# A two-layer attention kernel: the second layer's chunk ends in another order, with other banks and a share for GpSimd

## What was changed

At the ends of chunks 0 and 1, VectorE empties the first bank before the next chunk's first subtraction (`low1`) instead of after it, and `sum_z`, which makes a later chunk's row sums, comes after both banks are emptied. The last chunk collects its sums in banks 6 and 7 instead of 4 and 5, and its first product waits for the last exponential in those banks. The scale row is written to DRAM in column order (4 bytes at a time), so that VectorE reads `raw`, the banks and `zrow` in plain order. In the last chunk the bias is added to the input in step 6, and at its end GpSimd adds the first half of the output while VectorE does the second.

```diff
@@ -149,6 +149,7 @@
 GROUP = TPC * WIDTHS
 LEAD = GROUP + 2
 ROWS_AT = 14
+BIASED_AT = 6
 DOUBLE = (5, 10)
 
 
@@ -167,6 +168,11 @@
 SUM_AT = 1
 SCALED_AT = {2 * PAIRS + 3: (0, 0), 2 * PAIRS + 5: (0, 1), 2 * PAIRS + 8: (1, 0), 2 * PAIRS + 10: (1, 1)}
 Z_ORDER = [0, 2, 1, 3]
+
+
+def out_bank(n):
+
+    return 4 if n < QC - 1 else 6
 
 
 def z_count(n):
@@ -274,7 +280,7 @@
         z_rows = sb("z_rows", [P, TPC], F32)
         rz = sb("rz", [P, TPC], F32)
         rzg = sb("rzg", [P, QC, TPC], F32)
-        z_dram = nc.dram_tensor("z_dram", (QC, P, TPC), F32, kind="Internal").ap()
+        z_dram = nc.dram_tensor("z_dram", (QC, TPC, P), F32, kind="Internal").ap()
 
 
         with nc.sbuf_tensor("v0s", [P, 2 * N], F32) as v0s:
@@ -398,6 +404,8 @@
         s1_lo = sem("s1_lo")
         s1_sum = sem("s1_sum")
         s1_first = sem("s1_first")
+        x_biased = sem("x_biased")
+        y_pool = sem("y_pool")
         sum_halves = sem("sum_halves")
         sum_keys = sem("sum_keys")
         late_scaled = sem("late_scaled")
@@ -462,18 +470,23 @@
             def z_over(n):
 
                 sp.wait_ge(z_scale, z_count(n))
-                sp.dma_start(z_dram[n], rzg[:, n, :]).then_inc(z_out, 16)
+                sp.dma_start(z_dram[n].rearrange("t q -> q t"), rzg[:, n, :], allow_slow_non_contiguous=True).then_inc(
+                    z_out, 16)
                 sp.wait_ge(z_out, 16 * (n + 1))
                 if n >= 2:
 
                     sp.wait_ge(y_ready, (n - 1) * CT)
                 sp.dma_start(zrow[:, n % 2, :],
-                             z_dram[n].rearrange("q t -> (q t)").partition_broadcast(P)).then_inc(z_in, 16)
+                             z_dram[n].rearrange("t q -> (t q)").partition_broadcast(P)).then_inc(z_in, 16)
 
             def store(n):
                 for k in range(CT):
-
-                    sp.wait_ge(y_ready, n * CT + k + 1)
+                    if n < QC - 1:
+                        sp.wait_ge(y_ready, n * CT + k + 1)
+                    elif k == 0:
+                        sp.wait_ge(y_pool, 1)
+                    else:
+                        sp.wait_ge(y_ready, n * CT + 1)
                     sp.dma_start(out[:, n, k, :], xs[:, n, k, :]).then_inc(out_stored, 16)
 
             z_over(0)
@@ -757,7 +770,7 @@
 
             def attend1(u, n, part, lo, j, k):
                 step = n * PAIRS + u
-                return mm(ps[:, 4 + k, :], v1(2 * u + j)[:, 0, lo, k * P:(k + 1) * P],
+                return mm(ps[:, out_bank(n) + k, :], v1(2 * u + j)[:, 0, lo, k * P:(k + 1) * P],
                           part[:, u % SLOTS, j * BANK:(j + 1) * BANK],
                           start=u == 0 and j == 0 and part is phi and lo == 0,
                           stop=u == PAIRS - 1 and j == 1 and part is plo)
@@ -820,7 +833,10 @@
                     if u in (0, PAIRS - 1):
 
                         for k in range(CT):
-                            if u == 0 and n >= 1:
+                            if u == 0 and final:
+
+                                pe.wait_ge(pair_free, (QC - SUMMED) * GROUP)
+                            elif u == 0 and n >= 1:
                                 pe.wait_ge(y_scaled, (n - 1) * CT + k + 1)
                             for part, lo in products:
                                 if part is plo:
@@ -1122,6 +1138,11 @@
 
                 pool.wait_ge(s1_sum, step)
                 nc.gpsimd.tensor_tensor(zacc(n), zacc(n), prob[:, u % SLOTS, :], ALU.add).then_inc(s1_sum, 1)
+
+            pool.wait_ge(x_biased, 1)
+            pool.wait_ge(y_scaled, (QC - 1) * CT + 1)
+            nc.gpsimd.tensor_tensor(xs[:, QC - 1, 0, :], raw(QC - 1)[:, 0, :], xs[:, QC - 1, 0, :],
+                                    ALU.add).then_inc(y_pool, 1)
 
         @block.vector
         def _(dve):
@@ -1355,19 +1376,44 @@
                 nc.vector.scalar_tensor_tensor(out=xs[:, n, k, :], in0=raw(n)[:, k, :], scalar=gbv[:, k:k + 1],
                                                in1=xs[:, n, k, :], op0=ALU.add, op1=ALU.add).then_inc(y_ready, 1)
 
-            def by_tile(a):
-                return a.rearrange("p (t q) -> p t q", t=TPC)
-
-            def z_by_tile(n):
-                return zrow[:, n % 2, :].rearrange("p (q t) -> p t q", t=TPC)
-
             def scale_late(n, k):
                 dve.wait_ge(z_in, 16 * (n + 1))
                 dve.wait_ge(y_scaled, n * CT + k + 1)
-                nc.vector.tensor_tensor(by_tile(raw(n)[:, k, :]), by_tile(raw(n)[:, k, :]), z_by_tile(n),
+                nc.vector.tensor_tensor(raw(n)[:, k, :], raw(n)[:, k, :], zrow[:, n % 2, :],
                                         ALU.mult).then_inc(late_scaled, 1)
                 dve.wait_ge(late_scaled, n * CT + k + 1)
                 add_out(n, k)
+
+            def move_out(n, k):
+
+                if k == 0:
+                    dve.wait_ge(s1_first, n + 1)
+                else:
+                    dve.wait_ge(s1_av, (n + 1) * PAIRS)
+                if n < SUMMED:
+
+                    nc.vector.tensor_copy(raw(n)[:, k, :], ps[:, out_bank(n) + k, :]).then_inc(y_scaled, 1)
+                else:
+                    dve.wait_ge(z_in, 16 * (n + 1))
+
+                    dve.wait_ge(y_ready, (n - 2) * CT + k + 1)
+                    nc.vector.tensor_tensor(raw(n)[:, k, :], ps[:, out_bank(n) + k, :], zrow[:, n % 2, :],
+                                            ALU.mult).then_inc(y_scaled, 1)
+
+            def bias_input(n):
+
+                for k in range(CT):
+                    nc.vector.tensor_scalar(xs[:, n, k, :], xs[:, n, k, :], gbv[:, k:k + 1], None,
+                                            ALU.add).then_inc(x_biased, 1)
+
+            def end_out(n):
+
+                for k in range(CT):
+                    move_out(n, k)
+                dve.wait_ge(x_biased, CT)
+                dve.wait_ge(y_scaled, (n + 1) * CT)
+                nc.vector.tensor_tensor(xs[:, n, 1, :], raw(n)[:, 1, :], xs[:, n, 1, :],
+                                        ALU.add).then_inc(y_ready, 1)
 
             def chunk1(n, final):
                 for u in range(PAIRS):
@@ -1385,11 +1431,11 @@
                     if u + 1 < PAIRS:
                         low1(u + 1, n)
                     elif not final:
+                        if n < SUMMED:
+                            move_out(n, 0)
                         low1(0, n + 1)
                     if len(pairs) == 2:
                         reduce_pair(pairs[1], 6)
-                    if u + 1 == PAIRS and SUMMED <= n + 1 < QC:
-                        sum_z(n + 1)
                     if summed_at(step, SUM_AT - 1) is not None:
                         dve.wait_ge(s1_sum, n * PAIRS)
                         half = zacc(n - 1)
@@ -1397,22 +1443,17 @@
                                                 ALU.add).then_inc(sum_halves, 1)
                     if step in SCALED_AT:
                         scale_late(*SCALED_AT[step])
-
+                    if final and u == BIASED_AT:
+                        bias_input(n)
+
+                if final:
+                    end_out(n)
+                    return
                 if n >= SUMMED:
-                    dve.wait_ge(z_in, 16 * (n + 1))
-                for k in range(CT):
-                    if k == 0:
-                        dve.wait_ge(s1_first, n + 1)
-                    else:
-                        dve.wait_ge(s1_av, (n + 1) * PAIRS)
-                    if n >= 2:
-                        dve.wait_ge(y_ready, (n - 2) * CT + k + 1)
-                    if n < SUMMED:
-
-                        nc.vector.tensor_copy(raw(n)[:, k, :], ps[:, 4 + k, :]).then_inc(y_scaled, 1)
-                    else:
-                        nc.vector.tensor_tensor(by_tile(raw(n)[:, k, :]), by_tile(ps[:, 4 + k, :]), z_by_tile(n),
-                                                ALU.mult).then_inc(y_scaled, 1)
+                    move_out(n, 0)
+                move_out(n, 1)
+                if SUMMED <= n + 1:
+                    sum_z(n + 1)
                 if n >= SUMMED:
                     for k in range(CT):
                         add_out(n, k)
```

## The computation

```python
def _L0_conv_ref(x, Wq, bq, Wk, bk, Wv, bv, Wo, bo, gamma):   # C4 = 64
    q, k, v = (conv1x1(x, W, b).reshape(b, 64, 4096) ...)
    energy = jnp.einsum('bcn,bcm->bnm', q, k)
    att = softmax(energy.reshape(b, hw * hw), axis=-1).reshape(b, hw, hw)   # over the whole matrix
    out = conv1x1(jnp.einsum('bcm,bmn->bcn', v, att), Wo, bo)
    return gamma[0] * out + x

def _L1_conv_ref(x, Wq, bq, Wk, bk, Wv, bv, gamma):           # D = 32
    q = jnp.einsum('dc,bcn->bdn', Wq, xf) + bq[None, :, None]
    k = jnp.einsum('dc,bcn->bdn', Wk, xf) + bk[None, :, None]
    v = jnp.einsum('ec,bcn->ben', Wv, xf) + bv[None, :, None]
    energy = jnp.einsum('bdi,bdj->bij', q, k)
    attention = softmax(energy, axis=-1)
    out = jnp.einsum('bcj,bij->bci', v, attention)
    return gamma[0] * out + x

y = L1(L0(x))
```

## The kernel as it stood

| | |
|---|---|
| time, median of 3 runs | 585.32 us |
| the profiled execution's own time | 585.37 us |
| its span on the slowest core | 583.6 us |
| spans of all cores | 579.4 to 583.6 us |
| TensorE matmuls busy | 558.7 us (96%) |
| VectorE busy | 391.9 us (67%) |
| ScalarE busy | 383.9 us (66%) |
| GpSimd busy | 138.7 us (24%) |
| mean granted TensorE clock, slowest core | 0.997 of full speed |

### One profiled run, no edit

How to read it: one execution, slowest core, us unless ns; L and a number is a source line. 1 busy time by engine, 2 the same in 40 slices (tenths; PEclk the granted TensorE clock), 3 DMA queues, 4 the chain that set the end, 5 groups by cost and what they waited for, 6 DMA issues and landing times.

```text
span 583.6 us, 8712 instructions; the slowest of 8 cores (579.4 to 583.6 us)
## 1 busy us (share of the span) xinstructions
PE 558.7 (96%) x3534; PEld 336.5 (58%) x3534; DVE 391.9 (67%) x534; ACT 383.9 (66%) x555; POOL 138.7 (24%) x66
## 2 busy tenths in 40 slices
PE   4999999999999999999989999999999899999996
PEld 2564333333333333333379777877888788877885
DVE  3677877777777777720588878977666877864334
ACT  3754937575757575759496365548788778874562
POOL 0863000000000000000198149655666300000000
PEclk9999999999999999999999999999999999998999
DMA  8300000000000000000000000000100011202000
GB/s 220 127 0 2 1 1 1 1 2 2 1 1 1 2 1 2 1 3 1 2 0 1 1 0 2 0 0 2 19 1 1 0 20 38 53 0 55 1 0 37
DMA packets 4346, 8.80 MB, mean 15 GB/s; under 512 B 1234, under 2 KB 1490, under 8 KB 4306
## 3 DMA queue, kind: packets, MB, share of 16 engines
q1 hardware_dynamic: 4306, 8.24, 5.5%
HBM read 6.10 MB, written 2.11 MB: 14 GB/s over the span
## 4 chain that ended last, share of the span: by engine, by line
PE 87%; DVE 7%; issue 1%; DMA 1%; POOL 1%; ACT 1%; SPq 0%; DVEq 0%
PE ps L760 29%; PE ps L576 19%; PE ps L556 18%; PE ps L747 5%; PE ps L503 4%; PE ps L658 4%; PE ps L712 2%; PE ps L597 2%; DMA xs<-x_in 1%; DVE first_neg L1260 1%; PE ps L667 1%; PE ps L694 1%; DVE plo L1350 1%; POOL plo L1102 1%; DVE ring_halves L1162 1%
## 5 line engine op out<-in xcount | busy, mean ns | idle before, releaser
L556 PE MATMUL ps<-k0s,q0s 64*64 64x512 f32 x1024 | 132.2, 593 | 1.6 <-DVE ring_halves L1162 1.1
L1350 DVE TENSOR_TENSOR plo<-prob,phi 128x1024 fp32r<-128x1024 f32 x64 | 89.9, 1405 | 34.0 <-ACT prob L1030 34.0
L1021 ACT ACTIVATE phi<-ps 128x1024 fp32r<-128x1024 f32 x64 | 65.7, 1027 | 63.5 <-PE ps L747 63.0
L1266 DVE TENSOR_REDUCE unit_neg<-ps 128x1 f32<-128x1024 f32 x48 | 58.7, 1224 | 37.7 <-PE ps L658 37.4
L1124 POOL TENSOR_TENSOR att<-att,prob 128x1024 f32<-128x1024 f32 x30 | 74.0, 2467 | 39.7 <-DVE plo L1350 39.4
L556 PEld LDWEIGHTS ps<-k0s,q0s 64*64 64x64 f32 x1024 | 37.6, 133 | 71.4 <-issue 61.9
L760 PE MATMUL ps<-phi,v_low 128*128 128x512 f32 x256 | 70.6, 402 | 4.1 <-DVE att L1412 1.9
L1102 POOL TENSOR_TENSOR plo<-xs,phi 128x1024 fp32r<-128x1024 f32 x7 | 16.7, 2389 | 235.2 <-ACT phi L950 235.2
L760 PE MATMUL ps<-phi,v_high 128*128 128x512 f32 x256 | 69.7, 395 | 0.0
L1030 ACT ACTIVATE prob<-ps 128x1024 f32<-128x1024 f32 x64 | 65.3, 1021 | 0.0
L1162 DVE TENSOR_SCALAR_CACHE_REDUCE ring_values<-ps 128x1024 f32<-128x1024 f32 x40 | 49.0, 1224 | 21.6 <-PE ps L556 21.4
(11 more groups left out here) (138 smaller groups left out, 802.1 us busy)
## 6 DMA issues: line engine op xcount, KB each, us to landing
xs<-x_in SPq DMA_DIRECT2D x8, 512.0 KB, 11.5
y_out<-xs SPq DMA_DIRECT2D x8, 256.0 KB, 2.3
att<-z_dram SPq DMA_DIRECT2D x4, 256.0 KB, 4.8
att<-w_parts SPq DMA_DIRECT2D x1, 384.0 KB, 12.9
att<-w_parts SPq DMA_DIRECT2D x1, 256.0 KB, 4.4
wo0s<-w_o SPq DMA_DIRECT2D x1, 128.0 KB, 12.5
ident<-identity SPq DMA_DIRECT2D x1, 64.0 KB, 8.8
z_dram<-rzg SPq DMA_DIRECT2D x4, 2.0 KB, 4.1
```

Of the source, the lines that this page charges most:

```text
L556: last = mm(dst[h:h + D0, j, :], q0[half, t * P + h:t * P + h + D0], k0[half, cols(n)], start=True, stop=True)
L1021: nc.scalar.activation(phi[:, u % SLOTS, :].rearrange("p (k n) -> p k n", k=2), banks, ACT.Exp).then_inc(s1_hi, 1)
L1266: nc.vector.tensor_reduce(unit_neg[:, g // GROUP % 2, i, w:w + 1], ps[:, bank:bank + 2, :].rearrange("p k n -> p (k n)"), AX.X, ALU.max, n ...
L1350: nc.vector.tensor_tensor(plo[:, u % SLOTS, :], prob[:, u % SLOTS, :], phi[:, u % SLOTS, :].bitcast(F32), ALU.subtract).then_inc(s1_lo, 1)
```

## Measured

The edit saved 1.0% of the run time.

| kernel | time, median | ratio to the kernel before, 95% interval |
|---|---|---|
| before, beside it on the same chip | 585.36 us (585.29 to 585.41) | |
| changed | 579.09 us (578.83 to 580.03, 4 runs) | 0.9898 (0.9884 to 0.9911) |

The profiled execution took 580.03 us, the slowest of the four. In all that follows, times, ratios and spans leave out disturbed runs, in which some cores ran for long at a lower clock: one of nine of the kernel before, one of four with the new order alone, two of five without GpSimd's share.

The account below looks back on a forecast made before the run. The prediction took TensorE to bound the kernel in the second layer, with three waits for VectorE over the attention. 585.3 - 1.9 (first two ends) - 1.9 (third) + 0.2 - 0.8 (tail) = 580.9 us, 80% range 580.2 to 582.8.

Parts of the forecast that it names:

- The waits at the first two ends: First two chunk ends: with the copy before the subtraction, both TensorE waits for the sums' banks should go, -1.9 us.
- The wait at the third end: Third chunk end: the last chunk collects in banks the maxima left steps ago, so its first matmul waits for no move, -1.9 us.
- a VectorE that falls behind: Third end: moves, small operations and adds precede VectorE's second subtraction, ending just about when TensorE wants it; 0.2 us allowed back.
- The end: Tail: faster second move, one add on VectorE, GpSimd alongside; almost 1 us earlier, taken as -0.8 us because the two slow each other.
- The scattered writes "have many microseconds of slack": Scale rows' scattered writes, like the bias additions, have many microseconds of slack; no cost was put in the sum.
- The way to slower: Chunk starts: VectorE delivers late, ScalarE's maxima work slips, TensorE loses over 4 us in new waits, 586.5 us; slower: chance 0.02.

Follow-up runs that it names:

- the new order alone: Kernel before with only the first bank emptied ahead of the next subtraction at the ends of chunks 0 and 1, row sums after both moves: 581.95 us, ratio 0.9946.

## Review

### Why the prediction was wrong

The main cause of the 6.27 us is that TensorE no longer waits for the sums to leave their banks at the three chunk ends. With these two parts of the change alone (first bank emptied ahead of the next subtraction at two ends; last chunk's sums in the maxima's banks) the kernel took 580.72 us, 4.6 of the 6.3 us. The forecast of 4.4 us named this cause and the side, and was 1.8 us short. Two of its steps failed on that side: it priced the waits by the profile's list, 3.8 us less 0.2 given back, where they were worth 4.4, and it had no term for the clock, which fell behind one of them.

- **The waits at the first two ends: right in kind, too small.** The forecast took 1.9 us from the list of waits. Measured from energies to energies the two steps fell from 4.31 and 5.50 to 3.73 us each, 2.3 us after the 0.04 given back. The list counts idle time from the modelled end of the matmul before, which comes after the moment at which the next could have started.
- **The wait at the third end: the same, and no loss.** The forecast had 1.9 us less 0.2 for a VectorE that falls behind. The step fell by 2.09 us and nothing came back. The worry was sound for the old, slower moves: with the other banks alone, 0.38 us came back one step later; the moves in column order, 1.28 instead of 2.05 us for two, removed it.
- **The clock: the term that the forecast did not have.** On two of eight cores of the profiled kernel before, the granted clock was 0.50, 1.2 GHz, for some 3 us behind the third wait, at 1.6 us each, and one of them was the slowest core that sets the time. With the wait kept and the first two ends mended six of eight cores had it; in the five profiled kernels without that wait none of 40. What it is worth in the time is only a remainder: 1.3 us with the last chunk's banks alone changed (3.0 measured, 1.7 of steps), 0.6 us with both parts (4.6 measured, 4.0 of steps), 1.4 us with all but the column order (5.9 measured, 4.5 of steps and end). With the first two ends alone mended 0.9 us are left over although the low clock stayed, so not all of such a remainder need be the clock. The Trainium skill, TensorE: Matmul & The Clock Gate, "What's actually happening", gives two levels only, 1.2 and 2.4 GHz; a clock of 0.50 agrees.
- **The end: right in size, in part by luck.** 0.8 us were forecast, and the stretch from the last energies to the end fell from 11.16 to 10.33 us, 0.83. Without GpSimd's share it is 10.96, without the column order 10.61. The forecast had almost 1 us (its sum of 578.73, 0.7 and 0.7 is 580.13, not 580.15) and took some off because GpSimd and VectorE would slow each other. That did not show: 1.27 us for half of a 2.39 us addition, and 0.69 us for each of VectorE's.
- **The scattered writes "have many microseconds of slack": wrong.** The row itself came in time. But with the 4-byte writes ScalarE and VectorE stand still together near 423 us, for up to 3.8 us, and TensorE loses up to 4.2 us: on all eight cores when the column order was the only change, which made the kernel 1.9 us slower (587.02 us), on six of eight in the changed kernel, and on none without it. Taken out of the changed kernel the column order left the time as it was, 579.17 against 579.09 us, as the moves then cost 0.7 us more and the pause is gone.
- **The way to slower**, a VectorE late at each chunk start, did not come: the step after the second end changed by 0.04 us.

Steps 4.4 and end 0.8 make 5.2 us; the remainders put down to the clock add 0.6 to 1.4, and the pause takes back 0.3 to 0.7. That makes 5.1 to 6.3 us, and measured were 6.27, so up to 1.2 us may have a cause that is not shown. What also stays open: by which path the 4-byte writes stop two engines. When the column order was the only change, the write on one core was over almost 5 us before the pause, and the profile names no releaser on the core. A candidate that no run tested is the loading of instructions: its 28 packets took 0.5% of the DMA engines' time in the three kernels with 4-byte writes and 0.3% in the five without.

### What to carry to other kernels

Price a TensorE wait by the distance from one step's first matmul to the next, against a step without the wait, and not by its entry in the list of waits; here that made three waits of 3.8 us worth 4.4. Before removing one, look at the granted clock behind it on every core: a fall there can make the wait dearer on the slowest core than the median core shows. A transfer with slack for its own data may still cost: test a change of its packet count on its own, and look at the other engines for pauses without a releaser.

### What the runs showed of the hardware

- Behind a wait of 2.1 us at the third end the granted clock was 0.50 on 8 of 16 cores (kernel before and the first two ends alone); behind waits of 1.7 to 1.8 us, at that end with faster moves (8 cores) and at the second end in three kernels (24 cores), on none.
- Writing 2 KB from 128 partitions to DRAM in 512 pieces of 4 bytes, the time from issue to the issue of the read that awaits it was 8 to 26 us over the four rows of three kernels, against 1.4 to 7.2 us in 128 pieces of 16 bytes in five kernels.
- A VectorE product from PSUM took 0.69 us (128x512) with the operands in plain order and 1.06 with them by tile, where the scale row is read at a step of 4 elements.
- VectorE's subtraction (128x1024) took 1.21 to 1.23 us alone and up to 2.55 us where GpSimd's addition of 2.39 us ran beside it (kernel before, slowest core: 46 and 17 of them).
